# TensorE's tiles first in each state, over eleven states, with the down products two states behind and three gates on GpSimd

### What is the reference?

```python
# mixer: context (256 wide) into 512 channels, 16 states to a channel; z is the layer norm of x
x = einsum('ed,bld->bel', in_proj_w, ctx)
u = silu(causal_conv(x, conv_w, taps=4) + conv_b)
x_dbl = einsum('ke,bel->bkl', x_proj_w, u)          # 16 rows for delta, 16 for B, 16 for C
delta = softplus(dt_proj_w @ x_dbl[:16] + dt_proj_b)
for t: state = state * exp(delta_t * A) + delta_t * u_t * B_t; y_t = sum(state * C_t over the 16 states)
x2 = x + swapaxes((y + D * u) * silu(z))
# feed-forward, 512 -> 2048 -> 512
h = layernorm(x2)
out = x2 + (silu(h @ w_gate.T) * (h @ w_up.T)) @ w_down.T
```

### What was edited?

The 16 tiles of a unit are spread over the states 8 to 18, so that the last five are made in the first three states of the next unit, and ScalarE and VectorE take each tile one state after TensorE made it. In each state TensorE's tiles come first, then the projections and transposes, then the down products. The first half of the down products follows the tiles two states behind, and the second half lies in states 5 to 7; the residual sums in VectorE (`finish`) are at states 4 and 8. The tiles now have two PSUM banks in turn, the down products one, and the projections and the transpose of the mixer's rows share one; the second transpose uses the tiles' banks. Three elementwise products go from VectorE to GpSimd: `silu_z` (with one more pass in ScalarE), `step_u` and `gate_y`. The diff, cut to its core:

```diff
...
-TILE_SLOT = tuple(7 + k * 9 // HT for k in range(HT))
-TILE_BANK = (0, 1, 2)
-DOWN_BANK = (1, 3)
-TURN_BANK = (2, 0)
-ROWS_BANK = 3
+TILE_SLOT = (8, 9, 10, 10, 11, 12, 12, 13, 14, 14, 15, 16, 16, 17, 18, 18)
+DOWN_SLOT = ((10, 11, 12, 12, 13, 14, 14, 15, 16, 16, 17, 18, 18, 19, 20, 20),
+             (21, 21, 21, 21, 21, 22, 22, 22, 22, 22, 22, 23, 23, 23, 23, 23))
+TILE_BANK = (0, 1)
+DOWN_BANK = 2
+TURN_BANK = 3
...
+        def due(slots, u, n, inside):
+
+            now = [(u - 1, k) for k, s in enumerate(slots) if s == n and (inside or 0 <= u - 1 < UNITS)]
+            return now + [(u - 2, k) for k, s in enumerate(slots) if s == n + NST and (inside or 0 <= u - 2 < UNITS)]
...
+                if i == 1:
+                    wait(pe, conv_step, 2 * (TAPS - 1) * u + TAPS - 1 if not isinstance(u, int) or u > 0 else 0)
+                elif turns:
+
+                    pe.wait_ge(x2_ready, 2 * (u - 1))
+                else:
+                    wait(pe, dt_read, 2 * u)
...
-                for tile in tiles:
-                    pe.wait_ge(gu_ready, HT * w + max(tile, HT - 3 if t == 0 else 0) + 1)
-                    if t == 1 and tile == 0:
-
-                        pe.wait_ge(dt_read, 2 * min(w + 3, UNITS) if isinstance(w, int) else 2 * (w + 3))
-                    mm = nc.tensor.matmul(ps[DOWN_BANK[t]][:], gu[:, tile, t * P:(t + 1) * P], wd[:, tile, :],
-                                          start=(tile == 0), stop=(tile == HT - 1))
-                    if tile == HT - 1:
-                        mm.then_inc(down_done, 1)
...
+            def transpose_y(v, t):
+
+                if t == 0:
+                    pe.wait_ge(yg_ready, v + 1)
+
+                    pe.wait_ge(dt_read, min(2 * (v + 2), 2 * UNITS) if isinstance(v, int) else 2 * (v + 2))
+                else:
+                    pe.wait_ge(x2_ready, 2 * v + 1)
+                for et in range(ET):
+                    mm = nc.tensor.transpose(ps[TURN_BANK][:, et * P:(et + 1) * P],
+                                             gate[:, et, t * P:(t + 1) * P], ident[:])
+                mm.then_inc(yt_done, 1)
...
+            def transpose_norm(v, t):
+
+                pe.wait_ge(xh_ready, 2 * v + t + 1)
+
+                wait(pe, gu_ready, HT * (v - 1) + HT - 1 + t if not isinstance(v, int) or v > 0 else 0)
+                for k in range(DT):
+                    mm = nc.tensor.transpose(ps[TILE_BANK[t]][:, k * P:(k + 1) * P], rows[:, t, k * P:(k + 1) * P],
+                                             ident[:])
+                mm.then_inc(xht_done, 1)
...
+            def down(w, t, tile):
+
+                pe.wait_ge(gu_ready, HT * w + tile + 1)
                 if tile == 0:
 
+                    wait(pe, out_ready, 2 * w + t)
+                mm = nc.tensor.matmul(ps[DOWN_BANK][:], gu[:, tile, t * P:(t + 1) * P], wd[:, tile, :],
+                                      start=(tile == 0), stop=(tile == HT - 1))
+                if t == 1 or tile == HT - 1:
+                    mm.then_inc(down_done, 1)
+
+            def feed(v, tile):
+
+                if tile == 0:
+
                     pe.wait_ge(xlow_ready, 2 * (v + 1))
-                elif tile == 1 and prepares:
-
-                    pe.wait_ge(conv_step, 2 * (TAPS - 1) * (v + 3))
-                elif tile == 1:
-
-                    pe.wait_ge(out_ready, 2 * (v - 1) + 1)
-                elif tile > 2:
-                    pe.wait_ge(gu_ready, HT * v + tile - 2)
+
+                wait(pe, gu_ready, HT * v + tile - 1)
                 pe.wait_ge(wlow_loaded[tile % LOWS], 16 * (HT // LOWS * v + tile // LOWS + 1))
-                bank = ps[TILE_BANK[tile % 3]]
...
             def unit(b, h, inside):
                 u = HALVES * b + h
                 _, prepares, turns, downs = stages(u, inside)
-                if downs:
-                    down(u - 2, 0, range(HT))
-                if turns:
-                    transpose_y(u - 1)
-                if downs:
-                    down(u - 2, 1, range(4))
-                if prepares:
-                    project_in(u + 1, 0)
-                if downs:
-                    down(u - 2, 1, range(4, 12))
-                if prepares:
-                    project_in(u + 1, 1)
-                if downs:
-                    down(u - 2, 1, range(12, HT))
-                if turns:
-                    transpose_norm(u - 1)
-                    if not inside and u == 1:
-                        pe.wait_ge(high_made, HT)
-                        pe.wait_ge(wd_loaded, 16 * PAIRS)
-                for tile in range(HT):
-                    if turns:
-                        feed(u - 1, tile, prepares)
-                    if prepares and tile == 3:
+                for n in range(NST):
+                    for v, tile in due(TILE_SLOT, u, n, inside):
+                        if not inside and v == 0 and tile == 0:
+                            pe.wait_ge(high_made, HT)
+                        feed(v, tile)
+                    if turns and n in (2, 3):
+                        transpose_y(u - 1, n - 2)
+                    if prepares and n in (4, 6):
+                        project_in(u + 1, (n - 4) // 2, turns)
+                    if turns and n == 6:
+                        transpose_norm(u - 1, 0)
+                        transpose_norm(u - 1, 1)
+                    if prepares and n == 9:
                         project_x(u + 1)
-                    if prepares and tile in (5, 7):
-                        project_dt(u + 1, (tile - 5) // 2)
+                    if prepares and n in (11, 12):
+                        project_dt(u + 1, n - 11)
+                    for t in range(TT):
+                        for w, tile in due(DOWN_SLOT[t], u, n, inside):
+                            if not inside and w == 0 and t == 0 and tile == 0:
+                                pe.wait_ge(wd_loaded, 16 * PAIRS)
+                            down(w, t, tile)
...
+                act.wait_ge(zth_ready, 2 * u + 1)
+                nc.scalar.activation(tmp[:], tmp[:], ACT.Copy, scale=0.5, bias=0.5).then_inc(zth_ready, 1)
...
+                if not isinstance(v, int) or v > 0:
+                    act.wait_ge(down_done, (HT + 1) * (v - 1) + tile + 2)
+                nc.scalar.activation(gu[:, tile, :], ps[TILE_BANK[tile % 2]][:, 0:L], ACT.Tanh, scale=0.5
...
                 u = HALVES * b + h
                 scans, prepares, turns, _ = stages(u, inside)
                 for n in range(NST):
-                    if turns and n == 3:
+                    for v, tile in due(tuple(s + 1 for s in TILE_SLOT), u, n, inside):
+                        tanh_gate(v, tile, inside or v < UNITS - 1 or tile < HT - LOWS)
+                    if prepares and n in (5, 7):
+                        take_in(u + 1, 1 - h, (n - 5) // 2)
+                    if turns and n == 5:
                         norm_y(u - 1, 1 - h)
-                    if turns and n == 5:
-                        take_norm(u - 1)
-                    if prepares and n in (4, 6):
-                        take_in(u + 1, 1 - h, (n - 4) // 2)
-                    if prepares and n == 7:
+                    if turns and n == 7:
+                        take_norm(u - 1, 0)
+                        take_norm(u - 1, 1)
+                    if prepares and n == 8:
                         tanh_u(u + 1)
-                    if scans and n == 8:
+                    if scans and n == 9:
                         norm_z(u, h, b)
                         tanh_z(u)
-                    if prepares and n == 9:
+                    if prepares and n == 10:
                         take_rows(u + 1)
                         start_acc(u + 1, 1 - h)
-                    if prepares and n in (10, 11):
-                        soften(u + 1, 1 - h, n - 10)
-                    if prepares and n == 12:
+                    if prepares and n in (12, 13):
+                        soften(u + 1, 1 - h, n - 12)
+                    if prepares and n == 13:
                         soften_more(u + 1)
-                    for tile in range(HT):
-                        if turns and TILE_SLOT[tile] == n:
-                            tanh_gate(u - 1, tile, inside or u < UNITS or tile < HT - LOWS)
...
+            def silu_z(u):
+
+                pool.wait_ge(zth_ready, 2 * (u + 1))
+                nc.gpsimd.tensor_tensor(gate[:], gate[:], tmp[:], ALU.mult).then_inc(zgate_ready, 1)
+
+            def step_u(u, h):
+
+                pool.wait_ge(soft_step, 2 * (u + 1))
+                nc.gpsimd.tensor_tensor(delta[h][:], delta[h][:], tmp[:], ALU.add).then_inc(delta_ready, 1)
+
+            def gate_y(u, h):
+
+                pool.wait_ge(added, u + 1)
+                pool.wait_ge(zgate_ready, u + 1)
+                nc.gpsimd.tensor_tensor(gate[:], acc[h][:], gate[:], ALU.mult).then_inc(yg_ready, 1)
...
             def unit(b, h, inside):
                 u = HALVES * b + h
```

(159 more changed lines are left out.)

### What does the profiler show before the change?

The page is one execution under the profiler, slowest core; times in us unless marked ns, Lnnn a source line. Parts: engine busy times, 40 slices in busy tenths (PEclk is TensorE's granted clock), DMA queues, the critical chain, the costliest instruction groups (busy, mean ns, idle before and its releaser), DMA issues.

```text
span 1006.2 us, 12468 instructions
## 1 busy us (share of the span) xinstructions
PE 740.8 (74%) x3968; PEld 571.3 (57%) x3968; DVE 761.1 (76%) x1051; ACT 441.6 (44%) x1004; POOL 587.5 (58%) x350
## 2 busy tenths in 40 slices
PE   2301201797789897797689887798689898999998
PEld 1201101787358754686359844687359855974983
DVE  2489989887978698787988787877988798882220
ACT  2575634554345643554355633554355634431110
POOL 1656797555855677456865587446865588671000
PEclk9555555898989898998998998989999998999999
DMA  6585594477327843388327843478327845880520
GB/s 247 189 311 148 167 293 114 116 240 238 96 57 205 264 150 83 108 245 254 96 54 213 264 134 85 131 224 258 89 59 214 261 129 114 264 250 14 180 80 21
DMA packets 59795, 167.49 MB, mean 166 GB/s; under 512 B 6976, under 2 KB 7360, under 8 KB 59728
## 3 DMA queue, kind: packets, MB, share of 16 engines
q1 hardware_dynamic: 33808, 72.28, 21.7%
q10 hardware_dynamic: 17856, 65.02, 18.6%
q0 software_dynamic: 8064, 29.36, 15.6%
HBM read 124.43 MB, written 12.85 MB: 136 GB/s over the span
## 4 chain that ended last, share of the span: by engine, by line
DVE 37%; PE 30%; issue 15%; ACT 10%; POOL 3%; DMA 2%; ACTq 2%; DVEq 1%; SPq 1%; POOLq 0%
PE ps L464 15%; PE ps L438 11%; DVE st L902 10%; DVE st L883 6%; DVE st L897 6%; PE ps L380 3%; DVE gu L955 2%; ACTq L628 2%; DVE gu L949 2%; ACT ps_da L608 1%; DVE ps L839 1%; DVE gate L910 1%; ACT gu L633 1%; POOL st L751 1%; DVE u L847 1%
## 5 line engine op out<-in xcount | busy, mean ns | idle before, releaser
L751 POOL TENSOR_TENSOR st<-st,crow 128x1024 f32<-128x1024 f32 x128 | 324.7, 2546 | 278.0 <-DVE st L902 140.8
L464 PE MATMUL ps<-xhigh,whigh 128*128 128x256 f32 x1024 | 306.4, 299 | 64.0 <-DVE gu L955 28.4
L608 ACT ACTIVATE ps_da<-delta,decay 128x255 f32<-128x255 f32 (+1 forms) x512 | 221.6, 468 | 223.2 <-DVE st L902 129.5
L464 PE MATMUL ps<-xlow,whigh 128*128 128x256 f32 x1024 | 301.1, 294 | 0.0
L464 PE MATMUL ps<-xhigh,wlow 128*128 128x256 f32 x1024 | 301.0, 294 | 0.0
L464 PEld LDWEIGHTS ps<-xhigh,whigh 128*128 128x128 f32 x1024 | 206.8, 202 | 75.8 <-issue 33.6
L438 PE MATMUL ps<-wd,gu 128*128 128x512 f32 x512 | 231.6, 608 | 5.5 <-DVE gu L955 5.5
L464 PEld LDWEIGHTS ps<-xlow,whigh 128*128 128x128 f32 x1024 | 207.0, 202 | 0.0
L464 PEld LDWEIGHTS ps<-xhigh,wlow 128*128 128x128 f32 x1024 | 206.0, 201 | 0.0
L902 DVE TENSOR_TENSOR_SCAN st<-ps_da,carry,st 128x256 f32<-128x256 f32 x256 | 174.6, 733 | 6.5 <-ACT ps_da L608 3.4
L438 PEld LDWEIGHTS ps<-wd,gu 128*128 128x128 f32 x512 | 99.6, 197 | 122.4 <-issue 114.4
(11 more groups left out here) (73 smaller groups left out, 557.5 us busy)
## 6 DMA issues: line engine op xcount, KB each, us to landing
wlow<-low_parts ACTq DMA_DIRECT2D x124, 512.0 KB, 4.7
acc<-st POOLq DMA_DIRECT2D x56, 512.0 KB, 5.8
brow<-bc_rows SPq DMA_DIRECT2D x64, 256.0 KB, 4.2
crow<-bc_rows SPq DMA_DIRECT2D x64, 256.0 KB, 3.4
gu<-in_w_gu SPq DMA_DIRECT2D x10, 512.0 KB, 5.6
low_parts<-gu SPq DMA_DIRECT2D x10, 512.0 KB, 4.5
xch<-in_x SPq DMA_DIRECT2D x4, 1024.0 KB, 11.8
wd<-in_w_down SPq DMA_DIRECT2D x8, 512.0 KB, 5.4
```

Source lines behind the costliest of these rows:

```text
L464: mm = nc.tensor.matmul(bank[:, i * L:(i + 1) * L], weights, data[:, k, :], start=(k == 0 and m == 0), stop=(k == DT - 1 and m == 2))
L608: a = nc.scalar.activation(ps_da[i][:, e, 1 - h:], delta[h][:, et, 1 - h:], ACT.Exp, scale=decay[:, et, n:n + 1])
L751: nc.gpsimd.tensor_tensor(s[:], s[:], crow[n // 2 % 2][:, n % 2:n % 2 + 1, :].broadcast_to([P, ET, L]), ALU.mult).then_inc(scaled, 1)
```

### How fast was the old version?

| | |
|---|---|
| time, median of 3 runs | 1004.9 us (1002.23 to 1005.84) |
| the profiled execution | 1008.06 us, its span 1006.2 us |
| TensorE busy, matmuls | 740.8 us (74%) |
| VectorE busy | 761.1 us (76%) |
| GpSimd busy | 587.5 us (58%) |
| ScalarE busy | 441.6 us (44%) |
| mean granted TensorE clock | 0.87 |

### Did it help?

Run time went down by 5.1%.

The changed kernel takes 952.48 us (951.98 to 953.89) beside 1004.69 us before: a ratio of 0.9486, 95% interval 0.9465 to 0.9506. It is faster by 52 us, outside the forecast range of 968 to 1026 us. The profiled execution's span is 951.0 us instead of 1006.2 us.

A forecast was written before the change was run, and what follows sets the result against it. A loop through TensorE and VectorE was taken as the bound: stretch 74.5 us plus gap 36 us, a unit from 112.4 to about 110.5 us, 11 us off over six units, start and tail even; 994 us, range 968 to 1026.

The forecast's parts named there:

- The picture: Steady part: a loop through TensorE and VectorE bounds the kernel, each unit a tile stretch (65.1 and 70.5 us) and gap.
- start and end: Before and after the steady units: a later first tile trades against a shorter last gap, coming out about even.
- the size of the gap: Between tile stretches: five states instead of six, with some 4 us of waiting left, 36 us instead of 44.6.
- half a convolution: VectorE's work in the gap: gains a half of the convolution, about 2.9 us.
- The stretch: Tiles of a unit: 67.8 us takes in 8 us of down products, partly filling TensorE's idle 10 us: 74.5 us.
- The down products at the head of the old gap: Ahead of the next round's projections and transposes: 16 down products took 8.08 us of the chain.
- The gates: Three gates leave VectorE; only one, 2.1 us, lies in the gap and counts there.
- The strongest rival of the forecast: TensorE limits the stretch, 78 us; gap keeps 38 us; 116 us a unit, about 1027 us; slower had chance 0.37.

### Why was the prediction wrong?

The main cause of the gain is the new order: it leaves four of a unit's 16 states, instead of six and the end of a seventh, in the gap, that is, in the part of a unit between its last gated tile and the next unit's normalised rows, where VectorE works 35.1 of 43.1 us before and 25.3 of 26.2 us after. The rest of a unit is the stretch with the tiles. The gap fell from 43.1 to 26.2 us on the mean of four steady units, the stretch grew only from 69.1 to 76.5 us, and a unit from one set of normalised rows to the next from 112.2 to 102.6 us. The new order with the three gates left on VectorE had the same gap, 26.2 us, and took 965.1 us (ratio to before 0.964, 0.962 to 0.967), so 3.6 of the 5.1% came from the order. With the tiles packed into nine states instead of eleven, and all else as changed, the gap went back to 36.1 us and the time to 973.6 us (ratio 0.973), so about half of the gain, 2.4 of the 5.1%, hangs on these two states.

**The picture was right.** The prediction saw a loop through TensorE and VectorE, cut it into stretch and gap, and forecast a longer stretch and a shorter gap. Measured: a stretch longer by 7.4 us and a gap shorter by 16.9 us. That start and end came out about even, as forecast, was luck. They were to trade a later first tile against a shorter last gap; but the first tile began 7.3 us earlier, and from the last normalised rows to the end it took 8.5 us longer, as the last stretch grew from 47.7 to 64.6 us.

**The step that failed is the size of the gap: 36 us forecast, 26.2 measured.** It was made up of VectorE's old work in the gap, 35.7 us, less one state and the gate, plus half a convolution, which is 32.4 us, and some 4 us of waiting. But the new gap has two states fewer, not one: tiles are taken a state after they are made, so the last ones, made in state 2, are gated in state 3, and state 3 belongs to the stretch. That is another 4.1 us (an input of 1.2 and four scans of 0.73; 3.6 in every second unit, where a state has two scans of 1.21). The end of the old unit, which lay in the gap as well (the last scans and `times_u`, 1.4 and 1.2 us), and the first of the two sums of the mixer's residual, 0.7 us, went to the stretch with it. 32.4 less these 7.4 us is 25.0; the traces have 25.3. And the waiting of 8.0 us did not halve but fell to 0.9.

**The stretch came near its forecast by luck.** 74.5 us were forecast, 76.5 measured. The prediction charged 8 us for the 16 down products that moved in among the tiles. That price was half of theirs: the row it was read from holds eight products, with two records in the profile for each, and 16 took 15.7 us of TensorE in the kernel before. And they cost far less than either: down products took 15.1 us of a stretch instead of 3.2, and with 9.3 us of them taken out again, into a block ahead of the transposes and projections, the stretch was 2.0 us shorter, the gap 1.8 us longer and the time 953.8 us. Cut to 32 of their 512 columns, they made the stretch 0.7 us shorter; at that run's lower clock (0.89 in the stretch) the tiles' own matmuls took 2.0 us longer, and if all of that is added, an estimate, the cut was worth 2.7 us. So most of them lay in time in which TensorE would have waited. What lengthens the stretch is that it holds more of VectorE's states: VectorE's work in it rose from 56.5 to 61.0 us, although two of the gates had left it, and its waiting from 12.6 to 15.5 us. Work moved from a gap where VectorE is nearly the only limit into a stretch where it waits in part is repaid: nine states to eleven cost the stretch 6.8 us and saved the gap 9.9. What TensorE's clock adds was not isolated: the granted clock of the stretch rose from 0.92 to 0.98 with the change. The shorter gap doesn't hang on it, as VectorE works 25.3 of its 26.2 us, and with the block of down products a unit took 102.5 us at 0.93 in the stretch.

**The down products at the head of the old gap were a smaller cost than their time in the chain of waits.** The prediction's row had 8.08 us of them there. With every down product of the kernel before cut to 32 of its 512 columns a unit was 3.8 us shorter, of which 2.8 in the gap. The granted clock of the gap fell to 0.57 with the cut, from 0.91, and the projections and transposes took 2.7 us longer, so the cut alone was worth between 2.8 and 5.5 us of gap, the upper end being an estimate. The rest of the old gap's 8.0 us of waiting went with the new order too; which part of it did that (two states more for the chain of gate, transposes and norm, or the PSUM bank that the first projection no longer shares with a down product) was not isolated.

**The gates.** Of the three elementwise products that go from VectorE to GpSimd, the prediction counted one, 2.1 us a unit, as gain. Moved alone, in the old order, all three made the kernel slower, 1034.1 us (ratio 1.033, 1.030 to 1.035): `silu_z` stood behind the scaling of its state on GpSimd and took 2.3 us there, ScalarE idled for it, and the tile's tanh stood behind that wait in ScalarE's program, so that VectorE's waiting in the stretch rose from 12.6 to 20.3 us. In the new order, in which ScalarE needs the product three states after it is made instead of one, they gain: 0.949 with them against 0.964 without (ratios to before). The Trainium skill, "PSUM — Partial Sum Buffer", section "Engine vs sequencer instructions", has the queues of ScalarE, VectorE and GpSimd as strictly first in, first out; the trace with the three products moved alone agrees, with 4.88 us of idle time on ScalarE and 6.35 us on VectorE behind one late product.

**The other side.** The strongest rival of the forecast, TensorE as the limit with a stretch of 78 us and a gap of 38, had the stretch nearly right and the gap wrong by 12 us.

### What carries over to other kernels?

Where a pipeline alternates between a stretch in which two engines wait for each other and a gap in which one of them works alone, count which instructions lie between the two events that bound the gap, by program order and with every lag, before pricing anything: one state miscounted put 4.1 us a unit on the wrong side here. Check the count in a row of the profile against the program before taking a price from it: here two records were one product. Moving states out of the gap can pay even if the stretch grows, and matmuls put into a stretch where TensorE waits in part can cost far less than their own time, here 2.0 us for 9.3. When work is cut to see what it costs, look at the granted clock too, since it fell with the work here. An operation that goes to another engine brings its later end with it: find the first reader in the program order of every engine, for the same move cost 3.3% in one order and gained 1.6% in another.

### What did the runs show of the hardware?

`times_u`, a product on VectorE with both inputs in SBUF and its output in PSUM, took 1.21 us in the steady units before, and 3.3 and 5.7 us in turn after, 4.5 us on the mean. The timelines of VectorE and GpSimd in the changed kernel, two units:

```profile
430.18 3.32 DVE L879 SCALAR_TENSOR_TENSOR ps_du<-delta,u 128x1024 f32<-128x1024 f32 x1
...
530.33 5.68 DVE L879 SCALAR_TENSOR_TENSOR ps_du<-delta,u 128x1024 f32<-128x1024 f32 x1 [0.16 <-POOL delta L779]
```

```profile
430.03 2.38 POOL L747 TENSOR_TENSOR st<-st,crow 128x1024 f32<-128x1024 f32 x1 [3.62 <-DVE st L913]
...
529.97 4.94 POOL L747 TENSOR_TENSOR st<-st,crow 128x1024 f32<-128x1024 f32 x2
```

Started 0.15 us behind a GpSimd product of 2.38 us it takes 2.1 us more than alone, and started 0.36 us behind the first of two of them, 4.94 us together, 4.5 us more. Both times it ends 1.1 us after GpSimd, about its own length alone: it gets going when GpSimd is done. The Trainium skill, "SBUF — State Buffer", section "Who interferes with whom", says that a VectorE instruction with two SBUF inputs contends with a GpSimd instruction that reads SBUF, over a shared pair of ports that it calls an exclusive lock; these lengths agree.

So a part of what the gates took off VectorE came back through this one instruction. In the new order with the gates on VectorE it took 1.2 and 3.3 us in turn, 2.3 us on the mean, so the gates on GpSimd lengthened it by another 2.2 us a unit. That is most of why VectorE's work fell by 3.6 us a unit between these two kernels, and not by the 6.4 us that the three products had cost there (2.2, 2.0 and 2.3).
